# Sums of one tile in every step instead of two tiles in every second step, in an attention kernel on eight cores

**Profile.** The page is one execution under the profiler, slowest core; times in us unless marked ns, Lnnn a source line. Parts: engine busy times, 40 slices in busy tenths (PEclk is TensorE's granted clock), DMA queues, the critical chain, the costliest instruction groups (busy, mean ns, idle before and its releaser), DMA issues.

```text
span 123.9 us, 2766 instructions; the slowest of 8 cores (122.2 to 123.9 us)
## 1 busy us (share of the span) xinstructions
PE 113.3 (91%) x988; PEld 90.6 (73%) x988; DVE 62.3 (50%) x113; ACT 48.7 (39%) x129; POOL 34.7 (28%) x39
## 2 busy tenths in 40 slices
PE   0279999999999999999999988999999999999991
PEld 0157888584999999779999655867675337999990
DVE  0337982011596778957877988701403517312211
ACT  4113320003625647645654662976973018000000
POOL 6000240000004510014059953996000006930000
PEclk9999999999999999999999999999999999999999
DMA  2799999999999660002910000000000850021131
GB/s 54 155 285 306 278 315 327 331 361 338 344 345 324 168 273 0 5 0 79 388 67 0 0 0 0 0 8 0 8 0 0 297 234 5 5 106 53 53 148 64
DMA packets 4701, 17.73 MB, mean 143 GB/s; under 512 B 878, under 2 KB 1646, under 8 KB 3920
## 3 DMA queue, kind: packets, MB, share of 16 engines
q1 hardware_dynamic: 4688, 17.56, 42.5%
HBM read 16.25 MB, written 1.31 MB: 142 GB/s over the span
## 4 chain that ended last, share of the span: by engine, by line
PE 87%; DMA 4%; DVE 3%; issue 1%; ACT 1%; SPq 1%; DVEq 0%; ACTq 0%
PE PS L736 16%; PE PS L784 15%; PE PS L993 15%; PE PS L909 6%; PE PS L864 6%; PE PS L922 5%; PE PS L932 5%; DMA wq_f<-in_wq 4%; PE PS L749 3%; PE PS L815 3%; DVE mpart L565 2%; PE PS L878 2%; PE PS L868 1%; PE PS L709 1%; PE PS L823 1%
## 5 line engine op out<-in xcount | busy, mean ns | idle before, releaser
L784 PEld LDWEIGHTS PS<-fold,xT 128*128 128x128 f32 x160 | 18.4, 192 | 1.7 <-issue 1.7
L784 PE MATMUL PS<-fold,xT 128*128 128x56 f32 (+1 forms) x160 | 19.2, 276 | 0.0
L565 DVE TENSOR_REDUCE mpart<-PS 98x8 f32<-98x2048 f32 x8 | 18.2, 2273 | 0.3 <-PE PS L815 0.3
L436 ACT ACTIVATE e<-PS 128x784 f32<-128x784 f32 x16 | 12.6, 823 | 6.0 <-PE PS L909 5.8
L736 PE MATMUL PS<-x_hi,wq_hi 128*128 128x512 f32 x25 | 8.1, 454 | 6.2 <-ACT wq_hi L367 6.2
L426 ACT ACTIVATE ex<-PS,neg 128x124 f32<-128x124 f32 x32 | 11.2, 364 | 5.9 <-DVE neg L572 5.9
L993 PE MATMUL PS<-wo_hi,oT_hi 128*128 128x320 f32 x40 | 11.7, 312 | 0.0
L993 PE MATMUL PS<-wo_hi,oT_lo 128*128 128x320 f32 x40 | 11.6, 311 | 0.0
L341 POOL TENSOR_TENSOR ex<-ex,rinv 128x992 f32<-128x992 f32 x4 | 7.4, 1844 | 14.9 <-DVE rinv L578 11.7
L993 PE MATMUL PS<-wo_lo,oT_hi 128*128 128x320 f32 x40 | 11.5, 309 | 0.0
L362 POOL TENSOR_TENSOR xres<-xres,bias 128x640 f32<-128x640 f32 x4 | 6.2, 1575 | 17.6 <-DMA bias<-in_bias 17.6
(11 more groups left out here) (120 smaller groups left out, 195.6 us busy)
## 6 DMA issues: line engine op xcount, KB each, us to landing
xT<-in_xt SPq DMA_DIRECT2D x3, 1280.0 KB, 19.2
wqT<-in_wqT SPq DMA_DIRECT2D x1, 1600.0 KB, 14.4
wo_f<-in_wout SPq DMA_DIRECT2D x1, 1600.0 KB, 7.7
xT<-in_xt SPq DMA_DIRECT2D x5, 256.0 KB, 6.6
wq_f<-in_wq SPq DMA_DIRECT2D x4, 320.0 KB, 7.6
xres<-in_xres SPq DMA_DIRECT2D x1, 1280.0 KB, 7.1
wkca<-in_wkca SPq DMA_DIRECT2D x1, 960.0 KB, 9.9
wk<-in_wk SPq DMA_DIRECT2D x1, 960.0 KB, 16.5
```

Source lines behind the costliest of these rows:

```text
L436: nc.scalar.activation(e[p % E_BUFS].rearrange("p (s n) -> p s n", s=SETS), ps, ACT.Exp, scale=SCALE).then_inc(e_made, 1)
L565: nc.vector.tensor_reduce(mpart[:, :, d], PS[0:NQ, 0:R, :].rearrange("p r (o n) -> p (r o) n", o=2), AX.X, ALU.max)\
L784: last = mul(PS[:, 6 + g % 2, c0:c0 + len(hs) * GW], xT[:, n, j, at:at + P], fold[:, PIECE_AT[j, hs[0]]:PIECE_AT[j, hs[-1]] + 1, :].rearra ...
```

**Timings so far.**

| | before |
|---|---|
| time, median of 3 runs (lowest to highest) | 126.05 us (126.02 to 126.05) |
| the profiled execution's own time | 125.45 us |
| span of its slowest core, the one shown | 123.9 us |
| spans of the 8 cores | 122.2 to 123.9 us |
| granted TensorE clock | 1.0 of full speed on all cores |
| PE busy | 113.3 us (91%) |
| ACT busy, VectorE busy | 48.7 us (39%), 62.3 us (50%) |
| scores L909, 32 matmuls, mean of one | 9.4 us busy, 384 ns |
| exponentials L436, 16, mean of one | 12.6 us busy, 823 ns |
| ACT idle ahead of them, ended by L909 | 5.8 us of 6.0 |
| chain of waits: PE | 87% of the span |
| chain of waits: L909, L922 | 6%, 5% of the span |

**Reference program.**

```python
query = hidden_states @ Wq
keyt, valt = enc @ Wk, enc @ Wv
hs = _mha(query, keyt, valt)                 # first attention: 124 keys, 8 heads of 80
ca_q1 = jnp.einsum('btc,th->bch', ca, Wq_ca) # 4 tokens
ca_q1 = ca_q1[:, indices, :]                 # 384 rows spread over 2048
ca_hs1 = _mha(ca_q1, residual, residual)     # second attention: 2048 keys
ca_q2 = ca_hs1 @ Wq
ca_k2, ca_v2 = ca @ Wk_ca, ca @ Wv_ca
ca_hs2 = _mha(ca_q2, ca_k2, ca_v2)           # third attention: 4 keys
out = (hs + ca_hs2) @ Wout + b_out + residual
```

**Modification.** In each step from the fourth on, the loop now adds up one tile, `p - 3`; before, it added up the tiles `p - 3` and `p - 2` in each odd step. The tile 13, which the last step took as its second, follows behind the loop. Scores, exponentials, buffers and all other steps stay as they are.

```diff
                 if p in LATE:
                     kind, n = LATE[p]
                     steps[kind](n)
-                if p >= 3 and p % 2 == 1:
+                if p >= 3:
                     sums_of(p - 3)
-                    sums_of(p - 2)
+            sums_of(TILES - 3)
             probs_T(6)
             sums_of(TILES - 2)
             sums_of(TILES - 1)
```

**After the run.** The edit cost 1.0% of the run time.

| | before | after |
|---|---|---|
| time, median (lowest to highest) | 126.05 us (126.02 to 126.12) | 127.29 us (126.9 to 127.84) |
| ratio, 95% interval | | 1.0101 (1.0063 to 1.0139) |
| span of core 1 | 123.9 us | 125.0 us |
| spans of the 8 cores | 122.2 to 123.9 us | 123.5 to 125.4 us |
| first sums to the transposes L957, by the chain of each of the 8 cores | 14.68 to 14.70 us | 15.64 to 15.65 us |

The kernel got 1.0% slower: 1.24 us by the medians, 0.8 to 1.75 us by the interval. Core 6 is the slowest core of the profiled execution after, core 1 was that of before.

What follows compares the result with a forecast made beforehand. TensorE was taken to bound the second attention: five more turns cost 1.8 to 2.05 us, two removed waits return about 0.7, net 1.1 to 1.3. Forecast 126.05 + 1.1 = 127.15 us, range 126.5 to 127.6.

Steps and rivals of the forecast that it cites:

- TensorE sets the pace in the stretch: Second attention: the chain of waits runs on TensorE almost without a break; ScalarE's exponentials end a wait there only twice.
- Five turns more, of 0.36 to 0.41 us each: Second attention, scores to sums and back: 13 blocks of sums in place of 8, costing 1.8 to 2.05 us.
- The prediction's other reading, by the chain of waits: Price of a turn from chain times: 0.20 us with the scores, 0.16 for the way back, 0.36 the lower figure.
- The two waits come back, 0.7 us: Second attention: two waits of scores for exponentials go, four scores taking 0.92 us in place of 1.28; about 0.7 us gained.
- All of it reaches the end: After the sums: copy to ns, transposes and everything behind on in-order TensorE move by the whole net 1.1 to 1.3 us.
- The rival, gaps that are only waits: Ahead of sums and scores: 0.26 and 0.15 us merely waits, five turns free, time 125.35 us; chance of faster 0.10.

**Why the prediction was right, with one term too large.**

**The main cause.** The kernel became 1.0% slower (126.05 to 127.29 us) because TensorE turns from the scores' weights of 128 columns to the sums' weights of 25 columns and back five times more, and each turn there and back costs about 0.33 us, as the new weights are not loaded until the matmuls under way are within 0.06 to 0.08 us of their end. That is 1.65 us; two waits of TensorE for exponentials, which the change did away with, gave 0.71 us back, and 0.94 us is left. With 128-column weights on both sides the kernel with one tile a step took 146.01 us and the one with two tiles 146.09 us: there a turn costs 0.01 us. With eleven turns more than the change has, a tile took 1.35 us in place of 1.03, 0.32 us for each turn, and the kernel 130.49 us.

**TensorE sets the pace in the stretch: held.** After the change its chain alternates 0.47 us of sums and 0.56 us of scores with no wait between them, and ScalarE waits 0.20 us for scores ahead of most of its exponentials there.

**Five turns more, of 0.36 to 0.41 us each: the count held, the size didn't.** Idle time stands ahead of the sums 13 times in place of 8. Two tiles in one step took 0.92 + 0.81 = 1.73 us and in two steps 2.06 us, so a turn is 0.33 us, and five are 1.65 us and not 1.8 to 2.05. The gaps of 0.26 and 0.15 us were read rightly, and stand unchanged in the profile after. But their sum isn't the whole difference: the loads of four scores in a row take 0.66 us and those of two take 0.30, so 0.06 us of waiting within the longer block goes when it is cut; and 32 loads of sums take 0.65 us, two times 16 take 0.62. The prediction's other reading, by the chain of waits, took its 0.16 us for the way back from a chain time (0.81) less a load time (0.65), and the two don't start together: by the chain alone, 16 sums more in a block cost (1.14 - 0.47) / 2 = 0.335 us, and a block of 16 takes 0.47, so that way is 0.13 to 0.14.

**The two waits come back, 0.7 us: held.** The rows of 0.12 and 0.11 us between two scores are gone, and with them 0.36 + 0.35 = 0.71 us.

**All of it reaches the end: held for what was measured.** From the first sums to the transposes of the sums core 1 took 0.96 us more, and its span grew from 123.9 to 125.0 us. On all eight cores this stretch went from 14.68 to 14.70 us to 15.64 or 15.65. The forecast was 1.1 to 1.3 us net. The medians differ by 1.24 us, nearer to it than the stretch is. That is no merit: the interval of 0.8 to 1.75 us holds 0.96 as well, and where the other 0.3 us lies, if it is there, wasn't settled. Ahead of the first sums, where nothing was changed, the cores of the two profiled executions differ by more than that: they reach the first sums from 0.48 us earlier to 1.02 us later than before.

**The rival, gaps that are only waits, fell.** With the semaphore wait ahead of the sums taken away the gap stayed at 0.26 us and the time at 126.93 us, where 125.35 us had been named for turns that cost nothing. Where a score matmul came without a wait ahead of it, in the kernel with eleven turns more, its gap stayed at 0.15 us.

The Trainium skill states in "TensorEngine Tiling (Array Packing)", Key Properties, that changing the tiling mode, and not just the tile, drains TensorE. The traces agree: gaps of 0.26 and 0.15 us stand where the width of the weights goes between 128 and 25 columns, none between the four column groups within a block of sums (16 loads in 0.31 us), and none where both sides are 128 wide, but for 0.18 us ahead of the first block of sums and 0.11 behind L843, whose weights have 96 columns. That TensorE drains there is the page's word and fits how the gap grows with what is under way (0.15 us behind sums of 98 columns, 0.19 behind one score matmul of 392, 0.26 behind two); the runs show the gap, that it ends as the matmuls under way end, and what makes it go, not the array's inside.

**What to carry to other kernels.**

Count how often TensorE changes between full-width and narrow weights, not only how many matmuls it does: here each change there and back cost 0.33 us, as much as the sums of a whole tile take within a block (0.335 us). Where narrow products alternate with wide ones, group as many of the narrow ones as the buffers allow, and accept a short wait for it: two waits of 0.12 and 0.11 us, with what hung on them, cost 0.71 us, and five turns 1.65. When such gaps show up as idle time without a releaser, compare with neighbours in the same trace that alternate and show none, as scores and transposes with weights of 128 and 124 columns do here.

**What the runs showed of the hardware that was not expected.**

A 25-column product is cheaper than a quarter of a wide one. Within a block, 16 of the matmuls with 25 columns take 0.335 us, 0.021 each; 16 with 128 columns take 1.76 us, 0.11 each: 5.3 times as much, for the same 98 columns that stream. It goes with the columns of the weights: 0.021 us over 25 is 0.84 ns a column, 0.11 over 128 is 0.86. So going to one width to save the turns lost 19 to 20 us here.

The gap behind the two products of L843 was the longest, 0.47 us, though these have weights of 96 columns and stream 320 columns, fewer than the scores' 392. The profile counts the two as four matmuls, and one product takes 0.54 us of the chain (1.08 for both), a score matmul 0.18.
